# Block scales made behind the quantised product, paired attention results, and a shared-out split of the first weights

## What was changed

Three pieces of work are moved, and all five lists of steps are ordered anew. (1) GpSimd no longer makes `q_scale` ahead of the product with the reciprocal, but after it (`keep_scale`), and waits for it before the last product; the number of instructions is the same. (2) The attention results are turned and divided for two groups of 4 heads at a time: 8 `out` steps in place of 16, with as many transposes, half as many reciprocals and divisions of twice the width, and `oT_raw` holds two groups. (3) Of the first weights' low part, half 0 goes to GpSimd and half 1 stays on VectorE; the fill of `v_pad` goes from VectorE to ScalarE, at the head of its list. The fillers in TensorE's list stand in other places and numbers, for example 8, 9, 3 and 5 around the first down projections (`dn.1.*`), where they were 15, 12, 1 and 1. A wait of ScalarE before `u` on the earlier half's product is added (`unit_before`).

```diff
...
+NO = NG // 2
...
-warm.10@0 tp.0.0@7 warm.1@0 tp.0.1@4 warm.13@0 qk.0.0@3 qk.0.1@0 warm.15@1 v.0@2 max.0.0.0@3 max.0.0.1@0 tp.1.0@5
-tp.1.1@2 warm.4@6 negmax.0.0@3 wt.0.0@6 wt.0.1@5 max.0.1.0@0 max.0.1.1@1 qk.1.0@4 negmax.0.1@6 max.0.2.0@3
-max.0.2.1@0 exp.0.0.0@6 exp.0.0.1@5 warm.1@2 negmax.0.2@4 max.0.3.0@3 max.0.3.1@6 pv.0.0.0@2 pv.0.0.1 warm.2@0
-out.0.0@2 exp.0.1.0@0 exp.0.1.1@4 negmax.0.3@2 max.1.0.0@6 max.1.0.1@2 warm.1@5 wt.1.0@5 max.1.0.2@0 wt.1.1@7
...
-exp.1.3.3@4 wt.5.0@1 pv.1.3.0@2 pv.1.3.1 pv.1.3.2 pv.1.3.3 u.1.2@5 out.1.3@0 u.1.3@1 hT.1.0@5 wt.5.1@0 warm.15@3
-dn.1.0@0 hT.1.1@4 warm.12@3 tpF.2.0@7 dn.1.1 warm.1@3 u.2.0@1 hT.1.2@7 u.2.1@4 dn.1.2@6 hT.1.3@1 warm.1@3 tp.2.0@3
-tpF.2.1@0 dn.1.3 u.2.2@2 u.2.3@4 tp.2.1@0 warm.1@7 hT.2.0@7 warm.1@1 qk.2.0@1 qk.2.1@4 dn.2.0@0 hT.2.1@3 v.2@7
-warm.1@6 dn.2.1 max.2.0.0@2 max.2.0.1@4 warm.2@6 hT.2.2@1 warm.1@6 negmax.2.0@3 max.2.1.0@4 max.2.1.1@0 dn.2.2@2
...
+warm.11@0 tp.0.1@3 warm.1@0 tp.0.0@4 warm.11@0 qk.0.0@0 qk.0.1@4 v.0@7 warm.3@1 tp.1.1@0 tp.1.0@7 warm.4@1
+max.0.0.0@6 max.0.0.1@4 warm.2@1 wt.0.0@3 warm.2@1 wt.0.1@5 negmax.0.0@4 max.0.1.0@6 max.0.1.1@1 qk.1.0@0
+negmax.0.1@5 max.0.2.0@6 max.0.2.1@2 qk.1.1@0 exp.0.0.0@5 negmax.0.2@7 max.0.3.0@4 exp.0.0.1@1 exp.0.1.0@2
+max.0.3.1@4 wt.1.0@1 wt.1.1@7 pv.0.0.0@6 pv.0.0.1 exp.0.1.1@2 negmax.0.3@5 max.1.0.0@3 max.1.0.1@0 max.1.0.2@6
...
+pv.1.3.2 pv.1.3.3 tpF.1.1@4 out.1.1@6 warm.5@7 wt.5.0@4 wt.5.1@7 u.1.2@1 u.1.3@6 hT.1.0@2 warm.8@0 dn.1.0@7 hT.1.1@5
+warm.9@0 tpF.2.0@3 warm.3@0 dn.1.1 u.2.0@0 hT.1.2@6 u.2.1@4 dn.1.2@3 hT.1.3@7 warm.5@2 tpF.2.1@0 warm.1@2 dn.1.3
+tp.2.0@2 warm.4@6 u.2.2@0 tp.2.1@4 u.2.3@5 qk.2.0@4 qk.2.1@3 hT.2.0@0 v.2@2 warm.1@7 dn.2.0@5 hT.2.1@1 max.2.0.0@6
...
+vpad.0 w0.0 w0.1 tp.0.1 tp.0.0 qk.0.0 qk.0.1 wq.0.2 v.0 qpad.1.0 tp.1.0 tp.1.1 wt.0.0 wt.0.1 kpad.1.0 negmax.0.0
...
+kpad.0.0 kpad.0.1 ln.0.1.0 ln.0.0.0 ln.0.1.1 ln.0.0.1 tp.0.1 tp.0.0 w0.1 tp.0.1 tp.0.0 wq.0.0 ln.1.0.0 qk.0.0
...
+qpad.0.0 qpad.0.1 ln.0.1.0 ln.0.0.0 w0.0 masks.0 wq.0.1 ln.1.0.0 ln.1.1.0 wq.0.4 tp.1.0 tp.1.1 masks.1 wt.0.0 wt.0.1
...
         def quant_divide(eng, w, xn):
             n = xn.shape[-1] // BLK
-            eng.tensor_scalar(q_scale[w][:, 0:n], q_neg[w][:, 0:n, 0], -TIE_DOWN, None, ALU.mult)
             return eng.tensor_tensor(blocks(xn), blocks(xn), per_block(q_inv[w], n), ALU.mult)
+
+        def keep_scale(eng, ch, w, n):
+
+            ch.n += 1
+            eng.tensor_scalar(q_scale[w][:, 0:n], q_neg[w][:, 0:n, 0], -TIE_DOWN, None, ALU.mult).then_inc(ch.sem, 1)
+            return ch.n
...
+                if kind == "w0":
+                    pool.wait_ge(*at("w0_hi", step))
+                    pool.tensor_tensor(w_qkv0[1][:, i, :], w0_stage[:, i, :], w_qkv0[0][:, i, :].bitcast(F32), ALU.subtract)\
+                        .then_inc(sems["w0_lo0"], 1)
...
                 elif kind == "hq" and step[3] == 1:
                     n = step[2]
                     pool.wait_ge(*at("qh1", ("hq", i, n, 0)))
                     quant_divide(pool, 4 + n, h_part(h_raw, n)).then_inc(sems["qh2"], 1)
+                    kept[4 + n] = keep_scale(pool, pc, 4 + n, HALVES[n % 2][1] // BLK)
...
+                    pool.wait_ge(pc.sem, kept[4 + n])
                     quant_scaled(pool, 4 + n, h_part(hq, n), h_part(h_raw, n)).then_inc(sems["hq_ready"], 1)
...
                 elif kind == "out":
                     s = att(i)[1]
-                    cols = slice(step[2] * GH * HD, (step[2] + 1) * GH * HD)
+                    cols = slice(step[2] * 2 * GH * HD, (step[2] + 1) * 2 * GH * HD)
                     pool.wait_ge(*at("o_ready", step))
                     pool.tensor_tensor(xres[s][:, :, cols], xres[s][:, :, cols], o_tok[:, :, cols], ALU.add)\
                         .then_inc(sems["x_att"], 1)
...
-                    pe.wait_ge(*at("oT_ready", ("pv", i, step[2], key_tiles(i)[-1])))
-                    for t in range(T):
-                        last = pe.transpose(ps[:, s, t * P:(t + 1) * P], oT_raw[:, t * P:(t + 1) * P], ident[:, :])
+                    pe.wait_ge(*at("oT_ready", ("pv", i, 2 * step[2] + 1, key_tiles(i)[-1])))
+                    for u in range(2):
+                        for t in range(T):
+                            last = pe.transpose(ps[:, s, (2 * t + u) * P:(2 * t + u + 1) * P], oT_raw[:, u, t * P:(t + 1) * P],
+                                                ident[:, :])
...
+                if kind == "vpad":
+                    copy(v_pad[:, :, :, :], unit[:, 0:1].unsqueeze(1).unsqueeze(1).to_broadcast([P, 2 * T, NH, 2 * HD]))\
+                        .then_inc(sems["v_padded"], 1)
...
-                    if pv_last:
-                        act.wait_ge(*at("oT_tok", ("out", *pv_last[1:3])))
-                    pv_last = step
-                    copy(oT_raw, ps[:, s, 0:HS]).then_inc(sems["oT_ready"], 1)
+                    g = step[2]
+                    act.wait_ge(*at("oT_tok", ("out", i, g // 2 - 1) if g >= 2 else ("out", i - 1, NO - 1)))
+                    copy(oT_raw[:, g % 2, :], ps[:, s, 0:HS]).then_inc(sems["oT_ready"], 1)
...
-                    o4 = ps[:, s, 0:HS].rearrange("p (t j n) -> p t j n", t=T, j=GH)
+                    o4 = ps[:, s, :].rearrange("p (t j n) -> p t j n", t=T, j=2 * GH)
                     ch.link(dve.reciprocal(rsum[:, :, :], o4[:, :, :, HD]))
-                    tt(o_tok[:, :, g * GH * HD:(g + 1) * GH * HD].rearrange("p t (j n) -> p t j n", n=HD),
-                       o4[:, :, :, 0:HD], rsum[:, :, :].unsqueeze(3).to_broadcast([P, T, GH, HD]),
+                    tt(o_tok[:, :, g * 2 * GH * HD:(g + 1) * 2 * GH * HD].rearrange("p t (j n) -> p t j n", n=HD),
+                       o4[:, :, :, 0:HD], rsum[:, :, :].unsqueeze(3).to_broadcast([P, T, 2 * GH, HD]),
                        ALU.mult).then_inc(sems["o_ready"], 1)
                 elif kind == "tpO":
...
```

More of the change, by code:

```diff
@@ new lines @@
+max.0.0.0@6 max.0.0.1@4 warm.2@1 wt.0.0@3 warm.2@1 wt.0.1@5 negmax.0.0@4 max.0.1.0@6 max.0.1.1@1 qk.1.0@0
+negmax.0.1@5 max.0.2.0@6 max.0.2.1@2 qk.1.1@0 exp.0.0.0@5 negmax.0.2@7 max.0.3.0@4 exp.0.0.1@1 exp.0.1.0@2
+max.0.3.1@4 wt.1.0@1 wt.1.1@7 pv.0.0.0@6 pv.0.0.1 exp.0.1.1@2 negmax.0.3@5 max.1.0.0@3 max.1.0.1@0 max.1.0.2@6
+max.1.0.3@2 pv.0.1.0@4 pv.0.1.1 exp.0.2.0@0 exp.0.2.1@7 out.0.0@6 negmax.1.0@2 max.1.1.0@0 warm.1@4 max.1.1.1@2
+max.1.1.2@4 max.1.1.3@0 pv.0.2.0@7 pv.0.2.1 warm.2@6 wt.2.0@7 wt.2.1@2 exp.0.3.0@3 negmax.1.1@5 max.1.2.0@6
@@ new lines @@
+exp.0.3.1@0 max.1.2.1@1 max.1.2.2@3 pv.0.3.0@0 pv.0.3.1 exp.1.0.0@1 out.0.1@0 max.1.2.3@6 exp.1.0.1@4 exp.1.0.2@1
+v.1@3 wt.3.0@2 wt.3.1@4 exp.1.0.3@7 exp.1.1.0@5 pv.1.0.0@0 pv.1.0.1 negmax.1.2@2 max.1.3.0@3 max.1.3.1@6 pv.1.0.2
+pv.1.0.3 exp.1.1.1@3 exp.1.1.2@5 exp.1.1.3@7 max.1.3.2@0 max.1.3.3@3 exp.1.2.0@5 pv.1.1.0@2 pv.1.1.1 pv.1.1.2
+pv.1.1.3 exp.1.2.1@6 tpF.1.0@5 exp.1.2.2@1 negmax.1.3@0 u.1.0@4 u.1.1@0 out.1.0@6 exp.1.2.3@7 wt.4.0@3 exp.1.3.0@4
+pv.1.2.0@0 pv.1.2.1 pv.1.2.2 exp.1.3.1@6 exp.1.3.2@1 exp.1.3.3@3 pv.1.2.3 wt.4.1@5 warm.1@4 pv.1.3.0@6 pv.1.3.1
@@ new lines @@
+pv.1.3.2 pv.1.3.3 tpF.1.1@4 out.1.1@6 warm.5@7 wt.5.0@4 wt.5.1@7 u.1.2@1 u.1.3@6 hT.1.0@2 warm.8@0 dn.1.0@7 hT.1.1@5
+warm.9@0 tpF.2.0@3 warm.3@0 dn.1.1 u.2.0@0 hT.1.2@6 u.2.1@4 dn.1.2@3 hT.1.3@7 warm.5@2 tpF.2.1@0 warm.1@2 dn.1.3
+tp.2.0@2 warm.4@6 u.2.2@0 tp.2.1@4 u.2.3@5 qk.2.0@4 qk.2.1@3 hT.2.0@0 v.2@2 warm.1@7 dn.2.0@5 hT.2.1@1 max.2.0.0@6
+max.2.0.1@2 dn.2.1 hT.2.2@7 negmax.2.0@3 max.2.1.0@5 max.2.1.1@3 dn.2.2@7 warm.1@0 negmax.2.1@0 max.2.2.0@1
+exp.2.0.0@5 warm.2@3 hT.2.3@2 exp.2.0.1@0 max.2.2.1@3 dn.2.3 tp.3.0@1 negmax.2.2@0 exp.2.1.0@5 max.2.3.0@2
@@ new lines @@
+pv.2.0.0@7 pv.2.0.1 tp.3.1@6 max.2.3.1@4 warm.1@0 qk.3.0@6 exp.2.1.1@2 negmax.2.3@4 qk.3.1@0 pv.2.1.0@7 pv.2.1.1
+exp.2.2.0@3 out.2.0@7 exp.2.2.1@1 exp.2.3.0@5 exp.2.3.1@3 max.3.0.0@0 max.3.0.1@5 pv.2.2.0@4 pv.2.2.1 warm.2@7
+negmax.3.0@7 max.3.1.0@0 pv.2.3.0@7 pv.2.3.1 max.3.1.1@5 out.2.1@3 exp.3.0.0@1 negmax.3.1@0 max.3.2.0@5 tpO.2.0@7
+v.3@3 max.3.2.1@4 tpO.2.1@1 wo.2.0@7 exp.3.0.1@2 negmax.3.2@6 max.3.3.0@4 max.3.3.1@6 wo.2.1@3 exp.3.1.0@0
+exp.3.1.1@4 pv.3.0.1@6 pv.3.0.2 pv.3.0.3 negmax.3.3@1 tpF.3.0@0 tpF.3.1@2 exp.3.2.0@3 exp.3.2.1@5 pv.3.1.1@7
@@ L158 @@
+pv.3.1.2 pv.3.1.3 c.3.0@1 exp.3.3.0@2 out.3.0@4 exp.3.3.1@6 pv.3.2.1@0 pv.3.2.2 pv.3.2.3 c.3.1@2 pv.3.3.1@4 pv.3.3.2
+pv.3.3.3 c.3.2@7 out.3.1@2 c.3.3@5 tpO.3.0@3 tpO.3.1@1 c.3.4@2 warm.1@6 wo.3.0@4 wo.3.1@5 c.3.5@0 dc.3.0@5 dc.3.1
+dc.3.2 dc.3.3 warm.2@6 tpF.4.0@2 tpF.4.1@7 dc.3.4 dc.3.5 c.4.0@7 c.4.1@6 c.4.2@0 warm.3@3 c.4.3@1 c.4.4@3 dc.4.0@5
+c.4.5@4 dc.4.1 dc.4.2 dc.4.3 warm.2@2 dc.4.4 warm.1@2 dc.4.5
 """,
     "ACT": """
-w0.0 w0.1 tp.0.0 tp.0.1 qk.0.0 qk.0.1 wq.0.2 qpad.1.0 kpad.1.0 v.0 tp.1.0 tp.1.1 negmax.0.0 wt.0.0 wt.0.1 qk.1.0
@@ L171 @@
-c.3.0 c.3.1 h1.3.0 pv.3.3.3 h1.3.1 c.3.2 tpO.3.0 tpO.3.1 c.3.3 h1.3.2 h1.3.3 c.3.4 c.3.5 h1.3.4 h1.3.5 tpF.4.1
-tpF.4.0 c.4.0 c.4.1 h1.4.0 c.4.2 h1.4.1 h1.4.2 c.4.3 c.4.4 h1.4.3 c.4.5 h1.4.4 h1.4.5
```

(76 more changed lines are left out.)

54 lines of the change are left out of this document (2 added, 52 removed).

## The computation

```python
def fp4_quant_dequant(x):                      # along the last dim, blocks of 16
    xb = x.reshape(shape[:-1] + (shape[-1] // 16, 16))
    scale = jnp.maximum(jnp.max(jnp.abs(xb), axis=-1, keepdims=True) / 6.0, 1e-12)
    idx = jnp.searchsorted(_MID, jnp.abs(xb / scale))
    return (_GRID[idx] * jnp.sign(xb / scale) * scale).reshape(shape)

x = x + L0_attn(layernorm(x))    # softmax(q k^T, causal) v, w_qkv
x = x + L0_ffn(layernorm(x))     # fp4(silu(fp4(x) fp4(Wg)^T) * (fp4(x) fp4(Wu)^T)) fp4(Wd)^T
x = x + L1_attn(layernorm(x))    # window of 64, Wq Wk Wv Wo with biases
x = x + L1_ffn(layernorm(x))     # integer weights / 127
```

## Baseline

| | |
|---|---|
| time, median of 3 runs | 197.18 us (197.16 to 197.2) |
| profiled execution | 197.48 us; span 195.4 us on the slowest core (194.8 to 195.4 over the cores) |
| TensorE busy | 181.8 us (93%), the fillers among it |
| VectorE busy | 162.2 us (83%) |
| ScalarE busy | 103.5 us (53%) |
| GpSimd busy | 99.7 us (51%) |
| chain that ended last | TensorE 64%, VectorE 27%, issue 5%, ScalarE 1%, GpSimd 1% |

### Its profile

The page is one execution under the profiler, slowest core; times in us unless marked ns, Lnnn a source line. Parts: engine busy times, 40 slices in busy tenths (PEclk is TensorE's granted clock), DMA queues, the critical chain, the costliest instruction groups (busy, mean ns, idle before and its releaser), DMA issues.

```text
span 195.4 us, 4306 instructions; the slowest of 8 cores (194.8 to 195.4 us)
## 1 busy us (share of the span) xinstructions
PE 181.8 (93%) x1524; PEld 145.3 (74%) x1524; DVE 162.2 (83%) x341; ACT 103.5 (53%) x198; POOL 99.7 (51%) x142
## 2 busy tenths in 40 slices
PE   5999999998999999987799999997999999999992
PEld 2365886767576678674588989796899998997882
DVE  6898979999899999999989999997556485589751
ACT  3429767898669868653106151153561528644450
POOL 6239797879946799858656664415000003002251
PEclk9999999999999999999999999999999999999999
DMA  6805527724200200820000106400243004200101
GB/s 146 265 19 158 165 67 207 197 76 140 78 1 0 77 1 3 243 79 0 5 2 0 54 3 184 139 4 1 81 133 116 6 1 95 70 5 0 54 0 54
DMA packets 11860, 14.30 MB, mean 73 GB/s; under 512 B 1280, under 2 KB 10688, under 8 KB 11840
## 3 DMA queue, kind: packets, MB, share of 16 engines
q1 hardware_dynamic: 8960, 8.20, 13.8%
...
## 4 chain that ended last, share of the span: by engine, by line
PE 64%; DVE 27%; issue 5%; ACT 1%; POOL 1%; DVEq 0%; ACTq 0%
PE ps L757 7%; DVE negm L1270 6%; PE ps L946 6%; PE ps L793 6%; PE ps L991 5%; PE ps L975 4%; PE ps L899 4%; PE ps L874 4%; PE ps L808 3%; PE ps L826 3%; PE ps L834 3%; DVE work L558 3%; PE ps L870 3%; PE ps L829 3%; DVE q_neg L547 2%
## 5 line engine op out<-in xcount | busy, mean ns | idle before, releaser
L1270 DVE TENSOR_REDUCE negm<-ps 128x4 f32<-128x768 f32 (+4 forms) x40 | 38.9, 1001 | 1.7 <-PE ps L839 0.9
L1082 ACT ACTIVATE work<-ps 128x1024 f32<-128x1024 f32 (+3 forms) x40 | 32.0, 827 | 10.4 <-PE ps L874 7.3
L681 POOL TENSOR_TENSOR ln_rs<-ln_ve,neg_half 128x1 f32<-128x1 f32 x16 | 10.3, 644 | 46.7 <-DVE ln_ve L1176 46.6
L757 PE MATMUL ps<-identb 128*128 128x512 bf16 x94 | 26.1, 407 | 2.2 <-POOLq L636 2.2
L568 POOL TENSOR_TENSOR work<-work,q_scale 128x768 f32<-128x768 f32 (+4 forms) x18 | 17.7, 986 | 18.1 <-DVE work L559 17.5
L1014 ACT ACTIVATE work<-ps 128x256 f32<-128x256 f32 (+3 forms) x38 | 16.3, 435 | 9.9 <-PE ps L899 6.3
L554 POOL TENSOR_TENSOR work<-work,q_inv 128x768 f32<-128x768 f32 (+4 forms) x18 | 17.5, 970 | 0.0
L757 PEld LDWEIGHTS ps<-identb 128*128 128x128 bf16 x94 | 9.1, 103 | 11.2 <-issue 2.2
L899 PE MATMUL ps<-work 128*32 128x256 f32 (+3 forms) x352 | 17.4, 321 | 0.0
L826 PE MATMUL ps<-rows 127*128 127x128 f32 (+3 forms) x64 | 15.7, 355 | 1.0 <-DVE negm L1270 0.7
L865 PE MATMUL ps<-rows 128*128 128x256 f32 (+1 forms) x96 | 15.9, 296 | 0.1
...
## 6 DMA issues: line engine op xcount, KB each, us to landing
...
```

What stands on the lines that cost most here:

```text
L757: pe.matmul(ps[:, bank, :], identb[:, :], repeated(identb, 4), start=True, stop=True, skip_group_check=True)
L1082: act.activation(dst, head_columns(s, n, heads)[:, :, skip:n], ACT.Exp, scale=HD ** -0.5)\
L1270: dve.tensor_reduce(dst, src, AX_X, ALU.max, negate=True).then_inc(sems["max_done"], 1)
```

## Expected

VectorE was taken to bound the kernel mostly to about 90 us, TensorE's own products behind 140. Gains of 3.85 us less 0.6 left 3.2, of which 3.0 was kept: 194.2 us, range 191.3 to 197.2.

## Timing with the edit

Slower: a run takes 2.7% more time than it did.

The changed kernel took 203.33 us, against 197.19 us for the kernel before in the same runs: slower, ratio 1.0274 (95% interval 1.0249 to 1.03). Of its four executions one, at 214.83 us, was disturbed: it counts in the median and not in the ratio, and the others took 201.55 to 203.78 us.

What follows compares the result with a forecast made beforehand.

Steps and rivals of the forecast that it cites:

- a gain of 0.9 us at the start: Kernel start: GpSimd makes half the first weights' low part beside VectorE, taking 0.95 us from the chain; about 0.9 gained.
- The strongest way to the other side: Reordered lists: late paired results, score banks freed late, first weights' product late on GpSimd; about 198.5 us; slower 0.14.
- The paired results: Layer 0's attention: eight reciprocals and divisions become four, 3.95 to 2.6 us, gaining 1.35; layer 1's saving worth nothing.
- the 0.6 us counted for moving the fill of `v_pad`: The 1.765 us fill leaves VectorE; gaps waiting for scores just behind it cut the counted gain to 0.6 us.
- The block scale: Scale of 0.27 us ahead of each of 18 products; four taken as awaited by an otherwise idle VectorE, 1.0 us gained.
- the whole sum: Whole kernel: gains of 3.85 us less 0.6 for waiting pairs, balance 3.2 us, of which 3.0 was kept.
- 1.95 us of the sum: Terms ahead of layer 0's FFN: 0.6 us for the `v_pad` fill and 1.35 for layer 0's paired attention results.
- 0.6 us for pairs that wait: Loss: a pair's first group waits for its second; each half's last pair delays layer norm or output product; 0.6 us.

## Afterwards

### Why the prediction was wrong

The prediction was 194.2 us, a gain of 3.0; the kernel took 203.33 us against 197.19, and by the ratio it lost 2.7%.

**The main cause is the order of two transfers in SyncE's list.** In the changed list, a copy of 128 KB stands ahead of the 4 KB row of negated maxima of the second head group. The prediction gave this order no price. On the slowest core the row was issued at 28.53 us and landed 6.17 us later. TensorE, with a fixed list of its own, could do nothing else: on seven of eight cores it waited for that row, and on the eighth for the first group's row, which had no copy ahead of it and was late too. The waits on the two rows sum to 1.7 to 3.0 us a core, and on three cores the granted clock then fell to the lower of its two levels (0.73 in the mean from 35 to 40 us on the slowest core). With nothing but that order put back, no core waited for the second group's row and the kernel took 198.92 us: ratio to the kernel before 1.0085 in place of 1.0274. By these ratios, times 197.2 us, that is 3.7 of the 5.4 us lost. Where ScalarE's load of 512 KB was also moved behind the row, it took 198.46 (1.0059); the intervals of the two overlap. With the order put back the row also goes out ahead of that load, so which of the two transfers held it back is not told apart. The Trainium skill (DMA: Bandwidth & Descriptors, "Queues, rings and completion order") states that SyncE and ScalarE each own one row of rings on the same DMA engines, and that the descriptors of one ring are consumed in order. The trace agrees as far as it goes: behind the copy the second group's row took 5.6 to 6.7 us to land, and with the order put back the first group's row, with no copy ahead of it, took 2.9 to 3.8 us on the cores that waited for it. In the changed kernel that first row took 4.5 us on one core, so more than the place in the list plays a part.

**The second cause is the step that the prediction counted as a gain of 0.9 us at the start.** It reasoned that GpSimd would make half of the first weights' low part "beside VectorE", and so take 0.95 us out of the chain. On five of eight cores GpSimd's subtraction started 0.06 us ahead of VectorE's normalisation of the second token tile, and that normalisation took 2.03 us in place of 0.41. TensorE waited for it, and the first projection came at 12.4 us in place of 11.6; on the slowest core, where the clock fell as well (0.66 from 10 to 15 us), at 13.5. On the three cores where nothing was held up it came at 11.2, 11.4 and 11.6, so even there the step was worth 0.4 us at most and not 0.9. With the transfers in order, giving this half back to VectorE took the kernel from 198.46 to 197.02 us (1.0059 to 0.9979). By itself, with the rows still late, it gave a ratio of 1.0253 for 1.0274, which the intervals do not tell apart: the two stalls need not strike the same core, and only the worst core counts.
**The cores were taken as one.** The prediction worked on one core's rows. Before the change the eight cores ended within 0.6 us; after, the profiled spans ran from 195.4 to 199.8 us, for whether a core is struck depends on when its weights land (GpSimd's subtraction started at 7.36 us on one core, 7.71 on another) and on how late its rows of maxima are. The best core was only as fast as before.

**The strongest way to the other side was named wrongly.** It was said to be paired results that come late and score banks that VectorE frees late, with a late product of first weights on GpSimd, at 198.5 us. Neither stands in the chain at the two stalls: there TensorE waited for a transfer, and for VectorE's normalisation, not for score banks or for GpSimd's product. That all five lists are ordered anew was written down, but only VectorE's and GpSimd's parts were priced; the lists that only issue transfers were not read.

**The paired results were sized right in VectorE's time.** The prediction put a pair's reciprocal and division at 230 + 420 ns; they took 252 + 424, and the sum over both layers went from 7.9 to 5.4 us of VectorE. What that is worth in the kernel's time no run shows by itself, and the same holds for the 0.6 us counted for moving the fill of `v_pad`.

**The block scale was right in direction and near in size.** Four awaited scales of 0.27 us were counted as 1.0 us; alone on the kernel before, this part took 197.42 to 196.64 us, a gain of 0.78, all of it in layer 0's FFN.

**The gains do not last to the end.** With both stalls out (the row first, the load later, the weights' half back on VectorE), layer 0's FFN starts 3.2 us earlier than before (67.0 for 70.2 us). That this is as much as the whole sum said is luck: the 0.9 us at the start is not in that run, and the scale alone left that start at 70.2, so only 1.95 us of the sum could act there, and what gave the rest no run shows. The gain at the last down product is 0.6, and 0.4 in the time. The prediction charged 0.6 us for pairs that wait and nothing else against its gains. VectorE, with about the same work in that stretch (57.6 and 57.8 us), is idle for 5.3 us in place of 2.95. Its named waits grow by 2.7, of which 0.9 is for GpSimd's addition of a pair ahead of a layer norm and 0.7 for ScalarE's projections; that these waits are what costs the time is argued, not shown. Moving GpSimd's 2.4 us split of the attention weights from right ahead of the stretch (64.6 us) to 51.0 made the stretch 1.3 us shorter on one core and its start 1.2 later, with GpSimd idle for 1.7 us ahead of the moved step, waiting for ScalarE; the kernel took 197.16 us. Which piece of the new order would keep the 3.2 us stays open. And the whole change with both stalls out (ratio 0.9979, interval 0.9967 to 0.9992) is no faster than the scale alone (0.9961, 0.9945 to 0.9977): no run shows that the other pieces pay.
